# Running counts accumulated on PE and ScalarE in a GNN kernel, and attention scans taken right behind their logits

### Which function is being tuned?

```python
h = (x @ W).reshape(N, HEADS, HEAD_DIM)                       # layer 0, attention
e = leaky_relu(a_src[src] + a_dst[dst], 0.2)
e = exp(e - segment_max(e, dst)[dst])
out = segment_sum(e / segment_sum(e, dst)[dst] * h[src], dst)

msg = x[src] @ W_msg + edge_attr @ W_edge                     # layer 1, twice
agg = segment_max(msg, dst)

agg = segment_sum(h[src], dst)                                # layers 2 and 3, five times in all
```

### What does the change do?

- The sum of the running counts moves from VectorE (`scalar_tensor_tensor`, L1498) to TensorE: a third matmul in the same PSUM group multiplies the previous count by a diagonal matrix `KI`, the identity scaled by `STEP[:, 4]`, which ScalarE makes (four a slot). ScalarE then copies the sum from PSUM into `ACC` (four a slot).
- The one-hots and `KI` have buffers for two slots, not one; VectorE makes the 16 one-hots of a slot in one go.
- The resets of a slot fill all 96 columns (ScalarE), so that the maximum scan of a slot is one instruction and not two.
- In attention `logits(u)` stands right before `states(u)`, not a slot ahead, and ScalarE copies the rows of the slot before back and stores them before the exponentials of this slot, not after them.

```diff
@@ -147,10 +147,12 @@
     STAGE = BUF[:, 3 * T:3 * T + 2 * 5 * CH].rearrange("p (s a k) -> p s a k", s=2, a=5)
     EA = BUF[:, 2 * T:2 * T + 4 * P].rearrange("p (s a m) -> p s a m", s=2, a=2)
     ring0 = 2 * T + 4 * P
-    RHS = BUF[:, ring0:ring0 + CS * CW].bitcast(BF16).rearrange("p (j a c) -> p j a c", j=CS, a=2)
-    LO = BUF[:, ring0 + CS * CW:ring0 + CS * (CW + P)].bitcast(BF16).rearrange("p (j a c) -> p j a c", j=CS, a=2)
-    ring1 = ring0 + CS * (CW + P)
-    ACC = BUF[:, ring1:ring1 + CS * CW // 2].bitcast(BF16).rearrange("p (j c) -> p j c", j=CS)
+    RHS = BUF[:, ring0:ring0 + 2 * CS * CW].bitcast(BF16).rearrange("p (j a c) -> p j a c", j=2 * CS, a=2)
+    LO = BUF[:, ring0 + 2 * CS * CW:ring0 + 2 * CS * (CW + P)].bitcast(BF16).rearrange("p (j a c) -> p j a c", j=2 * CS, a=2)
+    ring1 = ring0 + 2 * CS * (CW + P)
+    KI = BUF[:, ring1:ring1 + CS * P].bitcast(BF16).rearrange("p (j c) -> p j c", j=2 * CS)
+    ACC = BUF[:, ring1 + CS * P:ring1 + CS * P + CS * CW // 2].bitcast(BF16).rearrange("p (j c) -> p j c", j=CS)
+    assert ring1 + CS * P + CS * CW // 2 <= 6 * T
     CNT16 = BUF[:, :].bitcast(BF16).rearrange("p (r c) -> p r c", r=3)
     CNT = BUF[:, 0:BLOCK]
     NOUGHT = BUF[:, BLOCK:BLOCK + 3 * DIM]
@@ -194,7 +196,7 @@
     max_flat = [STG[:, 0:DIM * K9], XTQ[:, 0:DIM * K9]]
     scales_flat = psX[:, 0:SW * K9]
     scales = scales_flat.rearrange("p (c k) -> p c k", k=K9)
-    reset_flat = psX[:, 0:DIM // 2 * K9]
+    reset_flat = psX[:, 0:DIM * K9]
     reset_cols = reset_flat.rearrange("p (c k) -> p c k", k=K9)
     most_all = sb("most_all", [P, 1])
     most_row = sb("most_row", [1, 1])
@@ -272,7 +274,6 @@
     OUTG = psO[:, 0:GB * OUT_COLS].rearrange("p (j c) -> p j c", c=OUT_COLS)
     ETERM = psO[:, :].rearrange("p (s b c) -> p s b c", s=2, b=2)
     psM = [psA, psB, psX]
-    step_sums = [psA[:, 0:CW], psB[:, 0:CW], psX[:, 512:512 + CW]]
     STEP_PS = psO[:, :].rearrange("p (a k) -> p a k", a=4)[:, :, 0:CH]
 
     inputs_loaded = sem("inputs_loaded")
@@ -325,6 +326,7 @@
     steps_loaded = sem("steps_loaded")
     acc_zeroed = sem("acc_zeroed")
     onehot_ready = sem("onehot_ready")
+    keep_ready = sem("keep_ready")
     counted = sem("counted")
     acc_ready = sem("acc_ready")
     flushed = [sem(f"flushed{j}") for j in range(CS)]
@@ -684,7 +686,7 @@
 
             m = MAX_PASSES.index(q)
             pe.wait_ge(out_used, out_group_base({1: MAX1, 2: MAX2}[q], "carry") + 1)
-            for u in range(SLOTS):
+            def terms_of(u):
                 s = u % 2
                 pe.wait_ge(ea_loaded[s], 16 * (m * ITERS + u // 2 + 1))
                 pe.wait_ge(eterm_used, m * SLOTS + u + 1)
@@ -692,14 +694,22 @@
                     mm = pe.matmul(ETERM[:, s, a, 0:4 * DIM], EA[:, s, a, :], WE[:, m, :, :].rearrange("k c d -> k (c d)"),
                                    start=True, stop=True)
                 mm.then_inc(eterm_ready[s], 1)
+
+            def count(u, j):
+                k, h = m * HALF + u * CS + j, u % 2 * CS + j
+                sums = psM[j % 2][:, 0:CW]
+                pe.wait_ge(onehot_ready, k + 1)
+                pe.wait_ge(acc_ready, k + 1)
+                pe.matmul(sums, LO[:, h, 0, :], RHS[:, h, 0, :], start=True, stop=False)
+                pe.matmul(sums, LO[:, h, 1, :], RHS[:, h, 1, :], start=False, stop=False)
+                pe.wait_ge(keep_ready, m * SLOTS + u + 1)
+                pe.wait_ge(acc_ready, k + 2)
+                pe.matmul(sums, KI[:, h, :], ACC[:, (j - 1) % CS, :], start=False, stop=True).then_inc(counted, 1)
+
+            for u in range(SLOTS):
+                terms_of(u)
                 for j in range(CS):
-                    k = m * HALF + u * CS + j
-                    sums = step_sums[k % 3]
-                    pe.wait_ge(onehot_ready, k + 1)
-                    if k >= 3:
-                        pe.wait_ge(acc_ready, k)
-                    pe.matmul(sums, LO[:, j, 0, :], RHS[:, j, 0, :], start=True, stop=False)
-                    pe.matmul(sums, LO[:, j, 1, :], RHS[:, j, 1, :], start=False, stop=True).then_inc(counted, 1)
+                    count(u, j)
             pe.wait_ge(acc_ready, (m + 1) * HALF + 2)
 
         def sum_by_counts(n, exact16):
@@ -899,6 +909,20 @@
             if f in (MAX1, MAX2, MEAN1, MEAN2):
                 root_rows(f, NG - 1)
 
+        def keeps(m, u):
+
+            if u >= 2:
+                act.wait_ge(counted, m * HALF + (u - 1) * CS + 1)
+            for j in range(CS):
+                keep = nc.scalar.activation(KI[:, u % 2 * CS + j, :], ident[:, :], ACT.Copy,
+                                            scale=STEP[:, 4, u * CS + j:u * CS + j + 1])
+            keep.then_inc(keep_ready, 1)
+
+        def take_counts(m, u, j):
+            act.wait_ge(flushed[j], 16 * (m * SLOTS + u + 1))
+            act.wait_ge(counted, m * HALF + u * CS + j + 2)
+            nc.scalar.copy(ACC[:, j, :], psM[j % 2][:, 0:CW]).then_inc(acc_ready, 1)
+
         def attention_pass():
 
             stored_rows = hist0.rearrange("(p t) w -> p t w", p=P)
@@ -922,17 +946,16 @@
             for u in range(SLOTS):
                 if u:
                     act.wait_ge(scanned, u)
+                    rows_back(u - 1)
+                    store(u - 1)
                 act.wait_ge(exp_in, u + 1)
                 nc.scalar.activation(EX[:, u % 2, 0, :, :], EX[:, u % 2, 0, :, :], ACT.Exp).then_inc(scales_made, 1)
                 nc.scalar.activation(weights, EX[:, u % 2, 1, :, :], ACT.Exp).then_inc(exp_done, 1)
-                if u + 2 < SLOTS:
-                    head_resets(u + 2)
                 act.wait_ge(scales_made, u + 1)
                 nc.scalar.copy(scales[:, :, 1:K9].rearrange("p (h w) k -> p h w k", w=HW),
                                EX[:, u % 2, 0, :, 1:K9].unsqueeze(2).broadcast_to([P, HEADS, HW, S])).then_inc(scales_ready, 1)
-                if u:
-                    rows_back(u - 1)
-                    store(u - 1)
+                if u + 2 < SLOTS:
+                    head_resets(u + 2)
                 c = (u - 2 - COLUMNS_SLOT) // 3
                 if (u - 2 - COLUMNS_SLOT) % 3 == 0 and c in range(CHUNKS):
                     act.wait_ge(stage_ready, c + 1)
@@ -946,11 +969,13 @@
             store(SLOTS - 1)
 
         def running_pass(f, q):
+            m = MAX_PASSES.index(q)
+
             stored_rows = hist.rearrange("(p t) w -> p t w", p=P)
 
             def column_resets(u):
                 nc.scalar.copy(reset_cols[:, :, 1:K9],
-                               reset[:, u * S:(u + 1) * S].unsqueeze(1).broadcast_to([P, DIM // 2, S])).then_inc(resets_ready, 1)
+                               reset[:, u * S:(u + 1) * S].unsqueeze(1).broadcast_to([P, DIM, S])).then_inc(resets_ready, 1)
 
             def rows_back(u):
                 nc.scalar.copy(ROWSW[:, u % RING, :, :],
@@ -962,13 +987,24 @@
 
             act.wait_ge(out_ready, out_group_base(f, "rows") + NG)
             act.wait_ge(pass_begun, q + 1)
+            act.wait_ge(steps_loaded, 32 * (m + 1))
+            act.wait_ge(counted, m * HALF + 1)
+            keeps(m, 0)
             for u in range(SLOTS):
                 if u:
+                    take_counts(m, u, 0)
                     act.wait_ge(scanned, q * SLOTS + u)
                 column_resets(u)
+                take_counts(m, u, 1 if u else 0)
                 if u:
                     rows_back(u - 1)
                     store(u - 1)
+                else:
+                    take_counts(m, u, 1)
+                take_counts(m, u, 2)
+                if u + 1 < SLOTS:
+                    keeps(m, u + 1)
+                take_counts(m, u, 3)
             act.wait_ge(scanned, (q + 1) * SLOTS)
             rows_back(SLOTS - 1)
             store(SLOTS - 1)
@@ -1460,10 +1496,8 @@
             link(nc.vector.memset(scales[:, :, 0:1], 0.0))
             link(nc.vector.memset(state_cols[1][:, :, S:K9], 0.0))
             dve.sem_inc(pass_begun, 1)
-            logits(0)
             for u in range(SLOTS):
-                if u + 1 < SLOTS:
-                    logits(u + 1)
+                logits(u)
                 states(u)
                 if u < 2 * TABLE_ITERS:
                     table_piece(u)
@@ -1482,28 +1516,16 @@
             link(nc.vector.memset(max_cols[1][:, :, S:K9], 0.0))
             dve.sem_inc(pass_begun, 1)
             dve.wait_ge(steps_loaded, 32 * (m + 1))
-
-            def one_hots(n):
-                j = n % CS
-                for a in range(2):
-                    ts(LO[:, j, a, :], iota16[:, 0:P], STEP[:, 2 + a, n:n + 1], None, ALU.is_equal)
-                    hot = ts(RHS[:, j, a, :], iota16[:, :], STEP[:, a, n:n + 1], None, ALU.is_equal)
-                hot.then_inc(onehot_ready, 1)
-
-            def accumulate(n):
-                j, k = n % CS, m * HALF + n
-                dve.wait_ge(flushed[j], 16 * (k // CS + 1))
-                dve.wait_ge(counted, k + 2)
```

(22 more changed lines are left out.)

### Where does the old version spend its time?

The page is one execution under the profiler, slowest core; times in us unless marked ns, Lnnn a source line. Parts: engine busy times, 40 slices in busy tenths (PEclk is TensorE's granted clock), DMA queues, the critical chain, the costliest instruction groups (busy, mean ns, idle before and its releaser), DMA issues.

```text
span 8209.2 us, 76664 instructions
## 1 busy us (share of the span) xinstructions
PE 4257.3 (52%) x19184; PEld 2470.2 (30%) x19184; DVE 5543.9 (68%) x13228; ACT 1494.6 (18%) x2140; POOL 4893.4 (60%) x5030
## 2 busy tenths in 40 slices
PE   2100000000156565565565656556565499999999
PEld 1000000000131111111113111111111298999999
DVE  4765555555568888888886888888888775222222
ACT  0222222222231111111111111111111200010000
POOL 6777777777637777777776777777777600000000
PEclk6555555555555555555555555555555599999999
DMA  5333333333224444444443444444444275766767
GB/s 145 86 93 86 85 86 84 87 84 86 66 81 131 130 131 130 130 129 131 130 132 100 132 131 130 129 130 131 131 130 130 83 254 204 268 225 228 267 227 247
DMA packets 642350, 1133.27 MB, mean 138 GB/s; under 512 B 164860, under 2 KB 422287, under 8 KB 641634
## 3 DMA queue, kind: packets, MB, share of 16 engines
q1 hardware_dynamic: 360256, 440.38, 16.9%
q0 software_dynamic: 159184, 251.10, 15.9%
q10 hardware_dynamic: 122578, 438.40, 13.3%
HBM read 716.67 MB, written 412.70 MB: 138 GB/s over the span
## 4 chain that ended last, share of the span: by engine, by line
POOL 57%; PE 20%; issue 18%; DVE 3%; ACT 1%; DMA 1%; DVEq 0%; SPq 0%; POOLq 0%; ACTq 0%
POOL CG L446 55%; PE psX L722 6%; PE psB L722 6%; PE psA L722 6%; PE psO L664 1%; POOL ad_starts L458 1%; POOL EG L503 1%; ACT X L1000 1%; POOL EG L438 0%; PE psX L656 0%; PE psO L782 0%; DVE BUF L1119 0%; DVE EG L1172 0%; PE psO L667 0%; DVE TB L1203 0%
## 5 line engine op out<-in xcount | busy, mean ns | idle before, releaser
L446 POOL DMA_INDIRECT CG<-table,BUF x4704 | 4535.2, 964 | 1567.1 <-issue 1432.1
L692 PE MATMUL psO<-WE,BUF 128*128 128x384 f32 x1568 | 1146.3, 886 | 364.6 <-DMA BUF<-in_edge_attr 355.7
L1490 DVE TENSOR_SCALAR BUF<-iota,EG 128x392 bf16<-128x392 f16 x3136 | 1012.9, 323 | 0.0
L765 PE MATMUL psA<-ident,F 128*100 128x128 f32 x1 | 0.5, 452 | 1740.1 <-DVEq L1403 1740.1
L1489 DVE TENSOR_SCALAR BUF<-iota,EG 128x128 bf16<-128x128 f16 x3136 | 853.6, 272 | 20.1 <-DMA EG<-step_rows 20.1
L472 POOL CAST CG<-EG x35 | 26.9, 769 | 1290.0 <-DVEq L1173 1290.0
L952 ACT COPY psX<-BUF 128x384 f32<-128x384 f32 x392 | 189.0, 482 | 3213.3 <-DVE STG L1523 1614.6
L692 PEld LDWEIGHTS psO<-WE,BUF 128*128 128x128 f32 x1568 | 460.4, 324 | 875.9 <-DMA BUF<-in_edge_attr 627.9
L1428 DVE TENSOR_TENSOR terms<-CG,ARENA 128x32 f32<-128x32 f32 x196 | 43.4, 222 | 794.1 <-DMA CG<-table,BUF 793.6
L765 PEld LDWEIGHTS psA<-ident,F 128*100 128x100 f32 x1 | 0.2, 159 | 1740.5 <-DVEq L1403 1740.5
L722 PE MATMUL psB<-CG,BUF 128*128 128x288 bf16 x4018 | 509.0, 287 | 7.3 <-DMA BUF<-counts 7.0
(11 more groups left out here) (276 smaller groups left out, 7039.2 us busy)
## 6 DMA issues: line engine op xcount, KB each, us to landing
BUF<-counts SPq DMA_DIRECT2D x245, 784.0 KB, 5.8
BUF<-counts ACTq DMA_DIRECT2D x245, 784.0 KB, 6.4
counts<-BUF SPq DMA_DIRECT2D x1572, 98.0 KB, 2.2
hist<-CG ACTq DMA_DIRECT2D x392, 384.0 KB, 2.6
hist<-CG ACTq DMA_DIRECT2D x196, 416.0 KB, 2.6
CG<-table,BUF POOLq DMA_INDIRECT x4704, 2.5
BUF<-in_edge_attr SPq DMA_DIRECT2D x392, 128.0 KB, 2.7
table<-TB SPq DMA_DIRECT2D x14, 336.0 KB, 2.6
```

What stands on the lines that cost most here:

```text
L446: pool.indirect_dma_start(out=rows_in[:, u % RING, k, :], out_offset=None, in_=tab, in_offset=bass.IndirectOffsetOnAxis(ap=SRC[:, u * S + ...
L692: mm = pe.matmul(ETERM[:, s, a, 0:4 * DIM], EA[:, s, a, :], WE[:, m, :, :].rearrange("k c d -> k (c d)"), start=True, stop=True)
L1490: hot = ts(RHS[:, j, a, :], iota16[:, :], STEP[:, a, n:n + 1], None, ALU.is_equal)
```

### How fast was the old version?

| what | value |
|---|---|
| time, median of three runs | 8210.19 us |
| time of the profiled execution, its span | 8211.12 us, 8209.2 us |
| GpSimd (POOL) busy | 4893.4 us, 60% |
| VectorE (DVE) busy | 5543.9 us, 68% |
| TensorE matmul (PE) busy | 4257.3 us, 52% |
| ScalarE (ACT) busy | 1494.6 us, 18% |
| chain that ended last | POOL 57%, PE 20%, issue 18%, DVE 3% |
| line 446, the gathers | 4704 of them, 55% of the chain |
| stretch of 1000 us in the first running pass: DVE, POOL, PE, ACT busy | 892.15, 760.40, 599.18, 194.35 us |
| stretch of 200 us in attention: DVE, POOL, PE, ACT busy | 106.14, 151.01, 0.00, 54.60 us |

### What happened to the run time?

Change in run time: +0.24%.

The changed kernel takes 8229.7 us (median of 20 runs, 8222.16 to 8238.13), the kernel before 8210.72 us beside it (20 runs). The ratio is 1.0024, 95% interval 1.0017 to 1.0031: slower by about 19 us.

The account below looks back on a forecast made before the run. GpSimd's gathers were taken to set the time. From 8210 us, 20 (less stretching), 4 (end of attention) and 2 (last counts) were subtracted, giving 8184 us, range 8145 to 8214 us.

Parts of the forecast that it names:

- What bounds the kernel: Where the change acts, GpSimd's back-to-back gathers set the time, with issue gaps of about 0.3 us; VectorE's relief widens slack.
- a later copy-back: Attention pass: copying rows back later costs nothing, since a buffer is wanted again only three slots later.
- if the stretching goes by gathers covered, a third of it, some 20 us, comes back: Running passes: a slot's one-hots in one go cover 2.6 gathers, not four, saving some 20 us.
- the 72 us of stretching: Running passes: gathers take 967 ns beside the one-hots against 944 in attention, 72 us over 3136 gathers.
- The strongest way to the other side: Running passes: sixteen gapless one-hots hold GpSimd off longer, 0.18 us more per slot, about 8275 us; slower by over 0.2%: 0.08.
- The end of the attention pass: Behind the last gather, no states of the slot before stand in the way any more, saving about 4 us.
- The last count of a pass: End of each running pass: the last count is stored a little earlier, saving 1 us a pass.

### Why was the prediction wrong?

The prediction was 8184 us (8145 to 8214), faster; measured were 8229.7 us, slower by 0.24% (0.17 to 0.31%).

**The main cause.** The kernel is set by GpSimd's gathers in all three edge passes, and each gather is held up a little when VectorE works on the one-hots. The change packs the sixteen one-hots of a slot (the comparisons that make the matrices for the edge counts) without the accumulations between them, so that a gather which begins at the wrong moment among them is held up by 0.22 to 0.45 us, which before never exceeded 0.15 us; and many gathers came to begin at just those moments. 251 gathers took over 1.1 us where none had, the mean gather of a running pass went from 967 to 976 ns, and the two passes from 3987.7 to 4013.6 us. Three runs show it. With a slow VectorE instruction of about 0.6 us put back behind every four one-hots, no gather was over 1.1 us and the kernel took 8212.8 us, no difference to before, with all the new ScalarE and TensorE work still there. With one instruction of 0.3 us ahead of the sixteen one-hots, the changed kernel took 8199.4 us; with 1.25 us of such instructions there, the time from one gather to the next, the loss was back and larger, 8248.1 us.

**What bounds the kernel: right.** The prediction said that GpSimd's issue sets the time, that VectorE's 850 us less would only widen a slack, that ScalarE's and TensorE's new work would fit in a slot and that a later copy-back would cost nothing. VectorE lost 852 us of work, its wait for rows grew to 3.2 us a slot, and no gather waited for a buffer.

**The step that failed: "if the stretching goes by gathers covered, a third of it, some 20 us, comes back".** The prediction counted the gathers that run beside one-hots, 2.6 a slot and no longer four, and took a third of the 72 us of stretching as gained. Fewer gathers are indeed stretched, 907 and not 1094. But the rule that each covered gather loses the same was taken from one-hots with an accumulation after every four, and 0.8 us was the longest row of them that the trace could show. In a row of 3.2 us a covered gather lost 162 ns or 48 ns on average, by where it began. The term of minus 20 us was plus 26 us. In the kernel before with the accumulations simply left out, where the gathers happened to lie better, it was minus 14 us over the two passes of one execution, but the median time was only 2.9 us lower (8205.9 for 8208.7 us, ratio 0.9985 to 1.0004): even there no gain clear of the noise was measured.

**The strongest way to the other side: right in kind, too large in size.** It said that one-hots without a gap hold GpSimd off longer, and gave 8275 us, with 0.14 us for each of 2.6 gathers a slot, 143 us in all. Measured, above 0.942 us a gather, were 104 us in all against 78 before. This way had been worked out and was given 0.08; that was far too little for a mechanism whose sign no row settled. The stretched gathers of before ran in step with VectorE (they started 1.32 us apart, as did the accumulations), which hints that the two engines' relative timing mattered and would be changed.

**The end of the attention pass: right in size, invisible in the time.** The wait fell by 3.9 us (4 were forecast); with the attention part alone the time had a ratio of 1.0000 (0.9991 to 1.0009). **The last count of a pass: about right.** 1 us a pass was forecast; the waits ahead of the last rows' gathers fell by 0.75 and 0.6 us.

**What stays open.** Why a gather's loss depends so much on where it begins in the row was not found. Why the alignment itself moved is only partly known. The one-hots follow the product of a slot by 3.49 us and not 3.52; between the two stands the scan, which is now one instruction and not two. The product, which starts when the slot's rows have landed, begins 0.13 us behind the latest gather's start in the changed kernel, 0.55 us in the one before, and 0.35 us in that without accumulations (medians). So rows land at another time within a gather. Whether this comes from the stores of counts and rows, which now go out at other moments, was not tested; through it the new ScalarE work may well have a part in the loss, though not by slowing the gathers itself.

### What carries over to other kernels?

When GpSimd's issue of gathers is the bound, the worth of a change on VectorE lies in what it does to the gathers, and their mean duration in the rows (944, 967, 976 ns) is the number to watch, not VectorE's busy time: here a change that took 852 us of work from VectorE cost 19 us. Look at the distribution of durations, not only at their mean, before extrapolating a loss from one packing of instructions to another. Where two engines run in near-step, try a shift of a fraction of the period before judging a rewrite; 0.3 us of useless work was worth 30 us here, and such a gain is as fragile as the alignment it rests on.

### What did the runs show of the hardware?

- **VectorE instructions hold up an indirect DMA's issue, by their form.** Beside one-input comparisons (float16 in, bfloat16 out, one after the other without a gap) a gather of 0.94 us takes up to 1.39 us; beside `scalar_tensor_tensor` with both inputs in SBUF one in each slot takes 3.98 us on average and up to 4.66 us, ending about 0.85 us behind the end of the row, while those that begin in the row's first 2.7 us take at most 1.39 us. With a `tensor_reduce` of 480 columns behind every four one-hots no gather took over 1.1 us. The Trainium skill, "SBUF — State Buffer", section "Who interferes with whom", says that VectorE and GpSimd share one pair of SBUF ports as an exclusive lock, taken by `tensor_scalar` in its two-port modes, and that `tensor_reduce` never contends; the last agrees with the run that has the `tensor_reduce`; the first fits these runs, but that the one-hots run in a two-port mode no trace shows.
- The same section says that an instruction with two SBUF inputs contends only with a GpSimd instruction that reads SBUF, and infers that descriptor generation, which needs the write interface, is spared. In these runs it is not: 391 gathers, whose indices lie in SBUF, took 3.98 us and not 0.94. The measurement decides; whether it is the read of the indices or the writing of descriptors that is held, no run here tells apart.
- The section also has the loser block for one whole instruction of the other. The long gathers lost 0.22 to 0.45 us beside one-hots of 0.23 to 0.5 us, which agrees; the 4.53 us of the gather shown beside two-source ones reach over nine of them, which does not.
- More work on ScalarE and TensorE did not lengthen the gathers: in the run that kept it and broke up the one-hots ScalarE was busy 2769.7 us for 1494.6 before, and a gather took 968 ns for 967.
